# Attention kernel: the load of the softmax sums moves ahead of the next operand loads, and its inversion from step 4 to step 6

**Trace summary.** How to read it: one execution, slowest core, us unless ns; L and a number is a source line. 1 busy time by engine, 2 the same in 40 slices (tenths; PEclk the granted TensorE clock), 3 DMA queues, 4 the chain that set the end, 5 groups by cost and what they waited for, 6 DMA issues and landing times.

```text
span 3075.6 us, 76422 instructions
## 1 busy us (share of the span) xinstructions
PE 2835.9 (92%) x26052; PEld 825.5 (27%) x26052; DVE 2564.2 (83%) x2634; ACT 2362.4 (77%) x4424; POOL 735.6 (24%) x1218
## 2 busy tenths in 40 slices
PE   7998999999999989999999999999999999999888
PEld 4641222222222222222222222222222222222223
DVE  7769988889998878888888888888888888889871
ACT  3424888888897877888787778788787887878776
POOL 1002212222221221222122212222222122222231
PEclk9987999999999999999999999999999999999999
DMA  5770111101111111111111111111111111111301
GB/s 183 219 228 4 36 35 36 31 27 36 37 36 44 40 33 45 44 33 45 43 46 29 42 47 43 32 43 47 44 34 41 47 38 36 44 46 41 75 17 49
DMA packets 169100, 159.59 MB, mean 52 GB/s; under 512 B 43483, under 2 KB 143195, under 8 KB 168279
## 3 DMA queue, kind: packets, MB, share of 16 engines
q1 hardware_dynamic: 168759, 154.88, 17.7%
HBM read 102.89 MB, written 51.23 MB: 50 GB/s over the span
## 4 chain that ended last, share of the span: by engine, by line
PE 59%; SPq 17%; issue 8%; DVE 7%; DMA 5%; ACT 3%; POOL 1%; DVEq 0%; ACTq 0%; POOLq 0%
PE ps_o L768 25%; PE ps_s L782 22%; SPq L350 11%; DVE maxes L1027 6%; DMA o_sum<-sums 5%; SPq L405 4%; PE ps_s L715 3%; PE ps_m L741 2%; PE ps_s L786 2%; PE ps_s L816 2%; ACT probs L663 2%; SPq L401 1%; PE ps_m L723 1%; ACT o_raw L646 1%; SPq L353 1%
## 5 line engine op out<-in xcount | busy, mean ns | idle before, releaser
L663 ACT ACTIVATE probs<-ps_s 128x512 f32<-128x512 f32 x4096 | 2223.1, 595 | 478.1 <-PE ps_s L782 437.1
L1027 DVE TENSOR_REDUCE maxes<-ps_m 128x1 f32<-128x1024 f32 x2048 | 2372.3, 1215 | 228.9 <-PE ps_m L741 219.7
L741 PE MATMUL ps_m<-kop,qop 48*128 48x512 f16 x4096 | 1335.3, 403 | 136.5 <-DVE maxes L1027 132.6
L782 PE MATMUL ps_s<-qop,kop 50*128 50x512 f16 x4096 | 1321.0, 398 | 56.4 <-issue 38.2
L768 PE MATMUL ps_o<-probs,vop 128*32 128x256 f32 x16384 | 1358.7, 407 | 6.7 <-ACT probs L663 2.3
L768 PEld LDWEIGHTS ps_o<-probs,vop 128*32 128x32 f32 x16384 | 336.8, 110 | 823.4 <-issue 517.6
L782 PEld LDWEIGHTS ps_s<-qop,kop 50*128 50x128 f16 x4096 | 261.6, 94 | 985.6 <-ACT probs L663 864.1
L564 POOL TENSOR_TENSOR a_tile<-a_raw,a_inv 128x256 f32<-128x256 f32 x48 | 35.0, 730 | 1266.1 <-DMA a_inv<-inverses 1266.1
L741 PEld LDWEIGHTS ps_m<-kop,qop 48*128 48x128 f16 x4096 | 259.6, 95 | 219.6 <-DVE maxes L1027 213.0
L509 POOL TENSOR_SCALAR shift_unit<-negmax 128x16 f32<-128x16 f32 x64 | 13.1, 204 | 817.3 <-DVE negmax L1032 817.3
L1055 DVE RECIPROCAL o_recip<-o_sum 128x16 f32<-128x16 f32 x63 | 15.9, 253 | 150.1 <-DMA o_sum<-sums 150.1
(11 more groups left out here) (108 smaller groups left out, 961.5 us busy)
## 6 DMA issues: line engine op xcount, KB each, us to landing
qop<-parts SPq DMA_DIRECT2D x384, 64.0 KB, 2.2
kop<-parts SPq DMA_DIRECT2D x384, 64.0 KB, 2.2
parts<-split SPq DMA_DIRECT2D x64, 256.0 KB, 3.4
values<-vbuf SPq DMA_DIRECT2D x16, 1024.0 KB, 5.8
vop<-values SPq DMA_DIRECT2D x64, 256.0 KB, 2.8
x_in<-x SPq DMA_DIRECT2D x16, 512.0 KB, 6.6
f_x<-x SPq DMA_DIRECT2D x64, 128.0 KB, 2.0
attn<-o_raw SPq DMA_DIRECT2D x252, 32.0 KB, 1.6
```

Of the source, the lines that this page charges most:

```text
L663: act.activation(probs[:, t % 2, j], ps_s[:, RING["score", t, j][0]], ACT.Exp, scale=SCALE).then_inc(s_pr, 1)
L741: mm = pe.matmul(ps_m[:, p, c], qop[MAX_ROW:MAX_ROW + KR, s, tile * P:(tile + 1) * P], kop[MAX_ROW:MAX_ROW + KR, s, (2 * p + c) * QC:(2 * ...
L782: pe.matmul(ps_s[:, RING["score", t, j][0]], kop[0:KS, u, t * P:(t + 1) * P], qop[0:KS, u, j * QC:(j + 1) * QC], start=True, stop=True).th ...
L1027: dve.tensor_reduce(maxes[:, par, tile, p:p + 1], ps_m[:, p], AX.XY, ALU.max).then_inc(s_mx, 1)
```

**Timings so far.**

| measure | value |
| --- | --- |
| median of 3 runs | 3071.04 us (3065.87 to 3083.88) |
| profiled execution, its time and its span | 3077.4 us, 3075.6 us |
| busy: PE / DVE / ACT / POOL | 2835.9 / 2564.2 / 2362.4 / 735.6 us |
| mean granted clock of TensorE | 0.942 of full speed |
| DVE idle before L1055 (the inversion), until the load of the sums landed | 150.1 us, in 63 inversions |
| PE idle before L741 (row scores), until DVE's maxima L1027 | 132.6 us |
| chain that ended last, by engine | PE 59%, SP queue 17%, issue 8%, DVE 7%, DMA 5% (o_sum<-sums), ACT 3% |

**Reference program.**

```python
xn = layernorm(x)                                   # (4, 2048, 256), eps 1e-5
# attention branch, per batch and head
q, k, v = (xn @ w.T for w in (w_q, w_k, w_v))       # split in 16 heads of 16
weights = softmax(q @ k.T * 16 ** -0.5)             # 2048 x 2048 for each of 64 heads
attn = concat_heads(weights @ v) @ w_o.T
# linear branch
ffn = mxfp4_pseudo_quant(xn, delta_act) @ mxfp4_pseudo_quant(weight, delta_w).T + bias
out = x + attn + ffn
```

**Patch.** The load of the sums is issued right after the stores of sums and rows, ahead of the 13 loads of a later head's operands, instead of behind them. The inversion on DVE stands after the maxima of step 6 instead of step 4. What follows the inversion keeps its place: the store of the inverses, which now comes behind the 13 loads and a wait for the later inversion, and the loads of a_raw and a_inv that wait for that store.

```diff
--- before.py
+++ after.py
@@ -68,7 +68,7 @@
 NPAR = 2 + 2 * NBLK
 POOL_STEPS = 15
 BANKS = 3
-TURN_T, PRODUCT_T, SUM_T = 10, 12, 13
+INVERSE_T, TURN_T, PRODUCT_T, SUM_T = 6, 10, 12, 13
 
 
 def ring_plan():
@@ -430,12 +430,12 @@
                                  ).then_inc(s_fx[(u + 1) % 2], 16)
                 if not first:
                     store_attn(before, up, g)
+                    load_sums(before, up, g)
                 if not first and not (last and u > 0):
                     sp.wait_ge(s_pv, g)
                     nxt = before + 1
                     load_head(nxt // (H // SLOTS), (nxt % (H // SLOTS)) * SLOTS + up, up)
                 if not first:
-                    load_sums(before, up, g)
                     store_inverses(before, up, g)
                 if finish:
                     f = g - H
@@ -1049,7 +1049,7 @@
                         if t in ahead:
                             a, tile = ahead[t]
                             take_max(KB * (g + a) + tile, (u + a) % 2, tile, p)
-                    if t == 4 and before:
+                    if t == INVERSE_T and before:
                         dve.wait_ge(s_sl, 16 * g)
                         dve.wait_ge(s_rst, 16 * (g - 1))
                         dve.reciprocal(o_recip[:], o_sum[:]).then_inc(s_ri, 1)
```

**Outcome.** Change in run time: +0.49%.

| | kernel before | kernel after |
| --- | --- | --- |
| median, fastest and slowest of 20 runs | 3072.14 us (3045.84 to 3083.88) | 3085.43 us (3064.43 to 3098.93) |
| ratio after to before, 95% interval | | 1.0049 (1.0029 to 1.0069) |
| profiled execution, its time and its span | 3077.4 us, 3075.6 us | 3087.35 us, 3085.6 us |
| mean granted clock of TensorE | 0.942 | 0.925 |

The kernel became slower by half a per cent. The page of the kernel after has these lines; the first two are the span and part 1, then the clock row of part 2, then groups of part 5 (busy time, mean ns of one, idle time before, and what ended it).

A forecast was written before the change was run, and what follows sets the result against it. Where the change acts, the head was taken to be bound by a wait, DVE's for the sums. 48 finishing heads at +86 us and 15 earlier heads at -54 us gave about +32 us, 3103 us, range 2960 to 3170 us.

The forecast's parts named there:

- The wait for the sums at step 4 and the low clock after it go: Step 4: DVE's 2.49 us wait and the later 3.1 us loss vanish; 15 earlier heads gain 3.6 us each, -54 us.
- The inversion does not come earlier, its chain keeps its length, and PE waits at step 10 for POOL: Finishing heads: inversion 2.1 us later, 8.56 us on to a_tile, POOL's split ready at 1046.0 us, PE waiting for it.
- PE waits there some 4 us: Step 10 of a finishing head: PE arrives near 1042.0 us and idles some 4 us until POOL's split at 1046.0 us.
- the turn comes 1.3 us earlier than before: Step 10 of a finishing head: the turn, before at 1047.35 us, comes 1.3 us earlier despite PE's wait.
- 3.1 us are lost to the low clock after it: After step 10's wait in a finishing head: if PE's clock falls again, work at twice its time loses 3.1 us.
- a finishing head takes 1.8 us more: Finishing heads: each takes about 1.8 us more if the clock falls again; 48 heads, +86 us.
- For the end of the kernel nothing of its own was forecast: Kernel's end: no separate term; all 48 finishing heads were charged about 1.8 us each, +86 us.
- The sum of +32 us: Whole kernel: +86 us for 48 finishing heads and -54 us for 15 earlier heads, about +32 us, giving 3103 us.
- The way to end faster, that the clock stays up through the wait,: Step 10: clock stays up, finishing head gains 1.3 us, total near 2955 us; chance of faster by over 0.5%: 0.30.

**Why the prediction was right in its mechanism and wrong in its sizes.**

The main cause of the outcome: the inversion at step 6 undoes what the earlier load gives, because POOL splits the maxima only behind the product that hangs on the inversion, and TensorE (PE) stands at step 10, the turn of the split maxima, until that is done (117.0 us in the whole kernel). With the load ahead and the inversion left at step 4 the kernel took 2860.09 us, 0.9238 of the kernel before; with step 6 as well it took 1.0049. With both as in the change, but POOL's split moved ahead of the product, it took 2854.50 us, 0.9220. With step 6 alone, the load of the sums left behind the 13 loads, it took 1.0034 of the kernel before (1.0009 to 1.0058), on a chip where the change itself took 1.0031 (1.0002 to 1.0059): at step 6 the load's move does nothing that these runs can show.

- *The wait for the sums at step 4 and the low clock after it go.* Right. DVE waits for the sums in one head of 63, and the 15 heads before the output tiles went from a mean of 41.48 us to 38.35 us. That gave 47 us; the prediction had 3.6 us a head, 54 us.
- *The inversion does not come earlier, its chain keeps its length, and PE waits at step 10 for POOL, which splits the maxima only behind the product.* Right, and shown: with the split ahead of the product, and all else as in the change, PE's 117.0 us of waiting at the turn were gone and the kernel took 0.9220 of the kernel before. From inversion to product the mean of the 43 heads is 7.40 us before and 7.69 us after.
- *PE waits there some 4 us; the turn comes 1.3 us earlier than before, 3.1 us are lost to the low clock after it, and so a finishing head takes 1.8 us more.* This is the step that failed, in its sizes: gain and loss nearly cancel. As means of 43 heads PE waited 2.21 us (95.0 us in all), the turn came 1.7 us earlier, and only 1.9 us were lost after it (table below). The wait was shorter because the chain from inversion to product had been read in one head, where it was 8.56 us, longer than the mean, and because PE was free for the turn 20.9 us after the head's first product with the values, where 20.1 us had been taken. So a finishing head, from inversion to inversion, went from 44.15 us to 44.40 us, +0.26 us and not +1.8 us: 43 heads cost 11 us where some 77 us were forecast. The wait that went, of PE for DVE's maxima, had been the same 2.21 us a head (95.2 us), and the mean granted clock of these heads was 0.94 with the one wait, 0.93 with the other and 0.99 with hardly any. The two waits end with different chains, and no run shows why they came out equal.
- *For the end of the kernel nothing of its own was forecast* (at 1.8 us a head its last four heads would add 7 us), *and there the change lost most.* From the 60th inversion to the end it took 229.85 us against 187.25 us. The wait at step 10 of the last head but one lowered the clock at a point after which no row scores are left for PE, and the clock stayed at 0.50 for some 95 us. With the split moved ahead of the product in that head alone, the last head ran at 1.00 and the stretch took 188.6 us.
- *The sum of +32 us* had the right sign, but by errors that offset each other: the loop was charged some 66 us too much, the end some 35 us too little. That the measured time lies so near the forecast is luck. The spans differ by 10.0 us, the medians by 13.3 us.
- *The way to end faster, that the clock stays up through the wait,* did not come about: in the finishing head of the kernel after that was followed the clock was 0.50 for 8 us right behind the wait.

| means of 43 finishing heads, us | before | after | load ahead, inversion at step 4 |
| --- | --- | --- | --- |
| from the head's first product with the values to the turn | 24.87 | 23.14 | 20.85 |
| from the turn to the next head's first product | 19.33 | 21.26 | 19.36 |

The 3.1 us were worked out by taking the work at the low clock to last twice its time. Where the same work can be compared at both levels, in the last head, it lasted less than that: the profile lists 100 to 105 matmuls in 20 us at 0.50, against 173 to 180 in the kernel before at 1.00.

The Trainium skill, in "TensorE: Matmul & The Clock Gate", section "HAM oscillation — how this bites in real kernels", counts the penalty of the lower clock as the time at it times one half. By that rule an estimate for the 95 us at 0.50 at the end is 47.5 us; with the wait of the last head but one taken out the stretch was 41 us shorter, so the trace agrees roughly. The same page, in its Part 1, "What's actually happening", says that activity releases the throttle. The trace does not agree, as far as listed busy time tells activity: in the last head of the change PE was listed as busy for 20.00 of 20.00 us in three windows in a row, and the clock stayed at 0.50.

**What to carry to other kernels.**

When a wait is taken out of an in-order program by moving its instruction later, follow everything that hangs on that instruction to the next in-order engine: here a store, two loads, a product, and behind the product, on POOL, a split that had nothing to do with it and that TensorE needs at step 10. Of two remedies for one wait, the earlier load was worth 7.6% alone, and the later consumer nothing alone, and together with the earlier load it lost that gain. A short wait has its price set by where it falls: 2.7 us in front of a stretch in which TensorE does not get its clock back cost some 41 us.

**What the runs showed of the hardware.**

The granted clock depended on what went before and not only on the work. The last head, with the same instructions, ran at 1.00 when it began at 1.00 (the kernel before, and the change with that one wait removed) and at 0.50 to its end when it began at 0.50 (the change, in both of its traces). In one of the two traces with the load left behind the 13 others and the inversion at step 6 the clock was back at 1.00 from 3060 us on, ahead of the last head's end at 3068 us; so it can come back within that head. In the two finishing heads looked at, one of the kernel before and one of the change, PE also computes row scores, and the clock was back at 1.00 some 7 us after the wait in the first and 10 to 11 us after it in the second. Why it stayed low in the last head was not tried.
